# RWKV's output stores: issued by the sync engine behind its loads, in place of ScalarE

**Profiler page.** One profiled execution on the slowest core, in us unless ns is written; L12 is line 12 of the kernel. 1 busy time (PEld: TensorE's weight loads), 2 busy tenths in 40 slices (PEclk: granted clock), 3 DMA queues, 4 the chain that ended last, 5 costly groups with the idle time before them and its releaser, 6 DMA issues. The chain is left out here.

```text
span 1507.3 us, 31010 instructions
## 1 busy us (share of the span) xinstructions
PE 1293.3 (86%) x11206; PEld 649.3 (43%) x11206; DVE 1206.9 (80%) x2268; ACT 1045.1 (69%) x1372; POOL 357.8 (24%) x586
## 2 busy tenths in 40 slices
PE   4777999999999999999999799985878537897784
PEld 2444443433434333333333257663434224775542
DVE  6888799998989899899997279997699637653665
ACT  3453699899999999999999666653865533564431
POOL 3221011221211222201101143220006732003552
PEclk9988599999999999999999899997988868998898
DMA  6887311423214042323300459736514426765563
GB/s 197 278 259 217 81 28 29 82 47 79 50 29 96 6 89 40 79 50 77 83 2 7 110 176 265 251 120 205 165 42 145 151 92 221 236 209 176 178 193 104
DMA packets 159207, 186.38 MB, mean 124 GB/s; under 512 B 18900, under 2 KB 135380, under 8 KB 158036
## 3 DMA queue, kind: packets, MB, share of 16 engines
q1 hardware_dynamic: 136056, 151.45, 36.1%
q0 software_dynamic: 6144, 16.79, 3.6%
q10 hardware_dynamic: 16864, 16.26, 3.1%
HBM read 100.81 MB, written 83.36 MB: 122 GB/s over the span
## 5 line engine op out<-in xcount | busy, mean ns | idle before, releaser
L1395 ACT ACTIVATE att_prob<-att_score,late_score_scale 128x1024 f32<-128x1024 f32 (+3 forms) x640 | 587.5, 990 | 50.9 <-PE att_score L1518 45.7
L1364 DVE TENSOR_REDUCE att_m_part<-att_mx 128x1 f32<-128x512 f32 (+3 forms) x928 | 542.7, 645 | 53.1 <-PE att_mx L1458 25.2
L1498 PE MATMUL att_pv<-att_prob,early_v 128*32 128x256 f32 (+3 forms) x4096 | 323.3, 404 | 0.5 <-POOL att_prob L1321 0.3
L1452 PE MATMUL att_mx<-early_kop,early_qop 48*128 48x512 f16 (+3 forms) x1168 | 297.2, 357 | 4.4 <-DVE att_neg_m L1334 2.1
L1518 PE MATMUL att_score<-early_qop,early_kop 50*128 50x512 f16 (+3 forms) x1280 | 259.0, 354 | 4.8 <-ACT att_prob L1395 1.7
L1321 POOL TENSOR_SCALAR_AFFINE_SELECT att_prob<-att_prob 128x256 f32<-128x256 f32 x256 | 103.0, 407 | 576.0 <-ACT att_prob L1395 573.1
L1452 PEld LDWEIGHTS att_mx<-early_kop,early_qop 48*128 48x128 f16 x1168 | 90.1, 95 | 146.8 <-DVE att_m_part L1364 95.0
L1498 PEld LDWEIGHTS att_pv<-att_prob,early_v 128*32 128x32 f32 x4096 | 90.8, 108 | 124.0 <-issue 87.1
L2347 PE MATMUL rwkv_prod<-blend_xm,late_mixT 128*128 128x512 f32 x192 | 100.9, 677 | 34.7 <-ACT rwkv_kvr L2302 16.3
L1518 PEld LDWEIGHTS att_score<-early_qop,early_kop 50*128 50x128 f16 x1280 | 71.4, 93 | 117.0 <-ACT att_prob L1395 85.8
L2577 POOL DMA_INDIRECT moe_yg<-results,routing_slot_i x64 | 62.6, 978 | 152.8 <-issue 124.0
(11 more groups left out here) (276 smaller groups left out, 1954.2 us busy)
## 6 DMA issues: line engine op xcount, KB each, us to landing
va<-qkv_v SPq DMA_DIRECT2D x8, 1024.0 KB
early_v<-va SPq DMA_DIRECT2D x8, 1024.0 KB, 5.3
moe_xt<-rows SPq DMA_DIRECT2D x30, 256.0 KB, 3.1
rows<-att_zeros SPq DMA_DIRECT2D x8, 928.0 KB
early_kop<-qk SPq DMA_DIRECT2D x48, 128.0 KB, 4.6
routing_xp<-parts SPq DMA_DIRECT2D x24, 256.0 KB
results<-moe_y ACTq DMA_DIRECT2D x24, 256.0 KB
results<-blend_x ACTq DMA_DIRECT2D x22, 256.0 KB
```

Of the source, the lines that this page charges most:

```text
L1364: nc.vector.tensor_reduce(cells[:, sides[0]:sides[-1] + 1, some], mx[:, banks[0]:banks[-1] + 1, 0:len(hps) * w].rearrange("p a (h w) -> p ...
L1395: nc.scalar.activation(prob[:, r % (PROBS * HP), :, n0:], score[:, at % 2, :, n0:], ACT.Exp, scale=late_weights.score_scale[:, 0:1])\
L1452: op = nc.tensor.matmul(bank[:, n * w:(n + 1) * w], qop[rows, slot, t, hp, i * P:(i + 1) * P], kop[rows, slot, hp, c * GT:c * GT + w], sta ...
L1498: op = nc.tensor.matmul(pv[at, cols], v[:, slot, j, at], prob[:, (st * HP + h // 2) % (PROBS * HP), h % 2, cols], start=(j == 0), stop=(j ...
```

**Timings so far.**

| what | value |
|---|---|
| time, median of 3 runs (lowest to highest) | 1509.06 us (1503.23 to 1517.19) |
| the profiled execution's time, and its span | 1509.15 us, 1507.3 us |
| busy over the span: TensorE, VectorE, ScalarE, GpSimd | 86%, 80%, 69%, 24% |
| busy from 1137 to 1183 us (46 us): TensorE, VectorE, ScalarE, GpSimd | 31.53, 43.46, 26.72, 35.95 us |
| busy from 1183 to 1232 us (49 us): the same | 18.37, 20.35, 15.38, 32.85 us |
| busy from 1232 to 1256 us (24 us): the same | 16.35, 14.31, 9.47, 0.46 us |

**Reference program.**

```python
xn = _layernorm(x)
x = x + _L1_attn_ref(xn, ...) + _L1_ffn_ref(xn, ...)

def _L1_attn_ref(x, ...):
    x_prev = jnp.pad(x[:, :-1, :], ((0, 0), (1, 0), (0, 0)))
    xk = x * time_mix_k + x_prev * (1.0 - time_mix_k)     # xv and xr likewise
    k = jnp.einsum('btd,ed->bte', xk, W_k)                # v likewise
    r = jax.nn.sigmoid(jnp.einsum('btd,ed->bte', xr, W_r))
    wkv = _wkv_scan(k, v, time_decay, time_first)         # recurrence over t
    return jnp.einsum('btd,ed->bte', r * wkv, W_o)

def _L1_ffn_ref(x, ...):
    ...
    router_probs = jax.nn.softmax(jnp.einsum('bsh,he->bse', x, router), axis=-1)
    topk_probs, topk_idx = jax.lax.top_k(router_probs, TOP_K)
    ...
    return routed.reshape(b, s, h) + shared_out
```

**Change tried.** The function that issues the stores moves from ScalarE's program to the sync engine's. There the two stores of group m-4 follow the load of group m's input in step m, and stand ahead of the loads of rows in that step. The copies stay on ScalarE.

```diff
@@ the sync engine
+            def store(n, half):
+                b, use, h = n % B, n // B, n * HALVES + half
+                sp.wait_ge(out_done, h + 1)
+                at = use * GT + b * T + half * GT // HALVES
+                sp.dma_start(mixed_d[at:at + GT // HALVES, :].rearrange("(j p) c -> p j c", p=P),
+                                    out(h).rearrange("p (j c) -> p j c", c=C)).then_inc(
+                                        mixed_late[b] if h // HALVES >= G - B else out_stored[h % OUTS], 16)
...
                     for c in range(XP):
                         load_rows(c)
+                if at[4] is not None:
+                    for half in range(HALVES):
+                        store(at[4], half)
                 for c in range(XP, CHUNKS):
                     if m == ROUTED + 1 + c // XP:
                         load_rows(c)
@@ ScalarE
-            def store(n, half):
-                b, use, h = n % B, n // B, n * HALVES + half
-                act.wait_ge(out_done, h + 1)
-                at = use * GT + b * T + half * GT // HALVES
-                nc.scalar.dma_start(mixed_d[at:at + GT // HALVES, :].rearrange("(j p) c -> p j c", p=P),
-                                    out(h).rearrange("p (j c) -> p j c", c=C)).then_inc(
-                                        mixed_late[b] if h // HALVES >= G - B else out_stored[h % OUTS], 16)
...
                     if last is not None:
                         copy_out(last, half)
-                        store(last, half)
```

**Predicted.** VectorE was taken to set RWKV's pace until 1183 us; then engines idle much of the time to 1232 us while GpSimd scatters. Terms -2 +3 +2 +3, about +6 us, gave 1515 us, range 1496 to 1536.

**After the run.** Faster: a run takes 0.92% less time than it did.

| | times | median |
|---|---|---|
| before, 10 executions | 1503.23 to 1517.19 us | 1511.79 us |
| with the change, 10 executions on the same chip | 1492.13 to 1501.44 us | 1498.11 us |
| ratio | 0.9908, 95% interval 0.9884 to 0.9931 | |
| before, 29 executions on another chip | 1478.44 to 1510.11 us | 1490.47 us |
| with the change, 12 executions on that chip | 1489.41 to 1500.53 us | 1494.57 us |

The two chips give opposite signs. The second ratio leaves out the eight slowest executions of the kernel before (over 1501 us), as the experiments' ratios leave out its slowest on their chips; by the medians of all it is 1.0028, so that the slowdown there hangs on those eight. With the change the time hardly moves from chip to chip; without it, it does. Four profiles of the unchanged kernel, three of them among the experiments, are the key to that.

What follows compares the result with a forecast made beforehand.

Steps and rivals of the forecast that it cites:

- the stores ahead of the loads: On SyncE, stores waiting in order delay row loads and the last group's input, which leaves some 4 us later.
- the last group's input: Its load leaves some 4 us later than 1160.49 us and ScalarE already waits for it: 3 us lost.
- clearing the semaphores after the last store: SyncE clears some seventy retired semaphores before the stage can close: an estimated 3 us lost.
- ScalarE's freed 8 us: Sixteen store issues and their waits leave ScalarE, mostly filling time it waits for others: 2 us gained.
- the scatters would end some 20 us later: Late row loads move GpSimd's scatter end from 1225 to about 1245 us, before the experts; perhaps 2 us lost.
- the sentence on the other side: Pauses between scatters spare engines unexplained waits: about 1495 us; chance 0.17 for faster by over 1%.
- TensorE's idle 14.37 us: TensorE's wait without a releaser during the scatters; no term in the sum, only spared in the faster case.

Runs made afterwards that it cites:

- the pauses alone: Against the kernel before, stores stay on ScalarE and the sync engine only waits, where the stores would stand, for the same group's copies: 1491.68 us, ratio 0.9966.

**Why the prediction was wrong.**

The forecast was 1515 us, 6 us slower, with 1496 to 1536 us as the range. Measured was 1498.11 us, 0.92% faster than the 1511.79 us of the same chip: inside the range, and the other way.

**The main cause.** While GpSimd scatters the token rows, TensorE's completion signals can reach ScalarE and VectorE late, in one case 22.2 us after the modelled end of the matmuls. With the scatters left out of the kernel before, no copy came late, and the stretch from the write of the tokens' slots, which starts the scatters, to the experts' stage fell from 119.7 to 82.6 us. In the kernel before ScalarE's waits for late signals (its idle time in front of results that were over by the trace), summed over that stretch, came to 34 to 37 us in three profiles and to 14 us in a fourth, with stretches of 120 to 122 us and of 104 us. With the change they were 15 to 17 us in both profiles, with stretches of 113.5 and 109.0 us. The times on the first chip, 1503 to 1517 us, lie where those of the three costly profiles do (1502, 1509 and 1509 us; the fourth took 1486 us), and against them the change gains; that these executions were of the costly kind is argued from their times, as only one of them was profiled. On another chip the kernel before took 1490.47 us in the median (1478 to 1510), and there the same change was slower, 1494.57 us (ratio 1.0052, 1.0021 to 1.0083; 1.0028 with the eight slowest executions of the kernel before counted in). There the forecast's +6 us nearly came out (4.1 us between the medians), by luck in part, since its terms were mis-sized as told below. So the gain is not a property of the change alone: it is what the change takes off a loss that the kernel before does not always have, less what the change costs.

**That the stores ahead of the loads would cost: right in kind, and too low.** The forecast put 3 us on the last group's input and 3 us on clearing the semaphores after the last store. With scatters left out of both kernels, and one profile of each, the move cost 8.2 us up to the last copy, with 12.1 us of waits for two inputs that had been waited for nowhere, and 3.9 us behind it, where the clears take 3.5 us; the times lie only 3.8 us apart (1476.35 us, and a single 1472.53 us on another chip). With the scatters the last group's input was waited for 1.3 us longer than before (7.93 in place of 6.60 us). Only this input was in the sum; the two before it are held back by stores in the same way (4.67 and 4.82 us waited for in the profile with the change, the former ahead of the slots).

**That ScalarE's freed 8 us would hardly count: right.** With the stores on the sync engine but behind the row loads, the ratio was 1.0040 (0.9992 to 1.0087; 0.9983 by the medians of all): no gain clear of noise. Without scatters, moving them gained nothing either (1476.35 with the move, 1472.53 us without).

**That the scatters would end some 20 us later and cost 2 us of the tail: the step that failed.** Counted from the slots they ended 10.8 us later. The copies that release the row loads came sooner themselves (group 3's second 52.3 us behind the slots, in place of 56.4), since the delay had been worked out from copy times that the late signals had set; and rows that had been loaded 9.9 us ahead of their first scatter were now loaded 4.6 us ahead. What failed is the price: the two pauses of 8.14 and 3.80 us that the held-back rows brought were booked as a cost of 2 us, and the late signals had no term in the sum, where they fell by 16.5 us between the two first profiles (33.8 to 17.3). With every store still on ScalarE, and the sync engine only waiting for the copies as it does with the change, they came to 15.9 us; with three pauses after 16 scatters each, which no copy sets, to 2.0 us. Those two runs show that spacing the scatters goes with fewer late signals, not that the spacing is what does it. The forecast had the pauses' relief only in the sentence on the other side, "about 1495 us", which is close to what came out on the first chip.

**TensorE's idle 14.37 us were left unexplained.** The profile names no releaser, and the forecast asked no further. It was TensorE waiting for ScalarE's copy, and the copy waiting for TensorE's signal of matmuls that were over 22 us earlier by the trace.

**What stays open.** Why the scatters make these signals late, and what puts an execution of the kernel before into the costly kind or the other, no run shows. That pauses work through the signals' lateness rests on few profiles: the fourth profile of the kernel before had 13.8 us without any pause, and the kernel with the stores moved behind the row loads, with no early pause, had 15.5 us in an execution 11.8 us under its own median. A rival was not tested: that the sync engine's 63 semaphore clears, run amid the scatters, make the signals later still. The kernels with pauses have moved these clears too. In the three costly profiles of the kernel before 23 to 25 us of the late signals end while the clears run, and these take 24.5 to 26.2 us in place of 3.5. The clears can't be all of it: 11 to 13 us of late signals come before the first clear, and with the change one wait of 12.6 us has no clear beside it. In the times the pauses alone gave 0.9966 (0.9926 to 1.0007), not clear of 1. Of the 9.0 us between the two first profiles, 6.2 us lie ahead of the first store, where nothing had changed; the slots were written anywhere from 1128.69 to 1135.74 us in the four profiles of the kernel before.

**What to carry to other kernels.**

A wait without a releaser, followed by several engines that start within a fraction of a microsecond, was here a signal that came late; ask of each such wait which copy or matmul it waits for, and give its length a term of the sum, for it may be the largest thing that a change of order moves. Before a gain of 1% is put down to a change, profile the kernel before several times: here one unchanged program had stretches of 104 and 121 us. A store put ahead of loads on one queue holds back every load behind it, and work that had been hidden behind the last store (here the clearing of semaphores, 3.9 us) comes to light.

**What the runs showed of the hardware.**

- Under the scatters of the kernel before, ScalarE's copies started up to 22.2 us after the modelled end of their matmuls; with three pauses of about 6 us after 16 scatters each no copy waited for a late signal, and without scatters none did either.
- The sync engine's 63 clears of semaphores took 24.5 us under the scatters (1205.5 to 1230.0 us) and 3.5 us with no scatter left to run (1238.8 to 1242.3 us).
- One unchanged kernel spread over 32 us on one chip (1478.44 to 1510.11 us), and the kernel with the change over 11 us there (1489.41 to 1500.53 us).
- With the scatters as the last work, the next stage began 5.5 us after the last of them had ended on GpSimd (1240.25 to 1245.8 us).
